# Four window-attention layers written out, with weight splitting, token loads and the first feed-forward group moved to earlier places

## The chip, the cores and the metric

The kernel runs on one core of one Trainium2 chip. The metric is the device time of one execution in microseconds (us); a run's time is the median of several executions. The engines are TensorE (PE in the profile, its weight loads PEld), VectorE (DVE), ScalarE (ACT), GpSimd (POOL) and SyncE (SP), which here only issues DMAs.

## The reference

A "macaron" block on 4096 tokens of 256 features in float32: a feed-forward stack at half weight, a causal attention, the same feed-forward stack again.

```python
x = x + 0.5 * _L0_ffn_ref(_layernorm(x), wqkv, q_scale, k_scale, wo, ln_g, ln_b, w1, b1, w2, b2)
x = x + _L0_attn_ref(_layernorm(x), wq, bq, wk, bk, wv, bv, wo, bo)
x = x + 0.5 * _L0_ffn_ref(_layernorm(x), ...)
```

`_L0_ffn_ref` is two layers (DEPTH = 2), each of this form, with WINDOW = 128, 8 heads of 64, and a hidden width of 682 (weights w1 256 x 1364, w2 682 x 256):

```python
def _layer(x, wqkv, qs, ksc, wo, lg, lb, w1, b1, w2, b2):
    q, k, v = jnp.split(shift_token(x) @ wqkv, 3, axis=-1)
    q, k = rotary_xpos(l2norm(q) * qs, l2norm(k) * ksc)
    x = x + local_attention(q, k, v) @ wo
    h = layernorm(shift_token(x)) * lg + lb
    a, g = jnp.split(h @ w1 + b1, 2, axis=-1)
    return x + (a * gelu(g)) @ w2 + b2
```

`shift_token` takes the second half of each token's features from the token before it. `_L0_attn_ref` is a causal attention with 16 heads of 16 over all 4096 tokens.

## The kernel before

The tokens stay in SBUF as `X` ("tokens" in the profile), 32 tiles of 128. The program is a row of blocks, each of them with one instruction stream for each of the five engines, and each ended by a barrier that all five, SP too, have to reach: `normalise_input`, then the stack `stack(0)`, whose two layers are one hardware loop `nc.Fori(0, DEPTH)` over `window_attention` and `mlp`, then `project_heads`, `causal_attention`, `project_out`, the stack again (`stack(1)`), and `join_output`. In the profiled execution the first attention lies from 29.9 to 491.7 us and its feed-forward from 492 to 714; the second pair follows until 1402, the third pair starts at 3428, the fourth at 4114.

The matrix products of the stack run on numbers that are split in two: a "high" part (ACT copies the float32 tile into an fp32r tile, which the profile calls CAST) and a "low" part (the tile minus its high part). Three products of parts make one product of float32 quality. So every weight is loaded raw, then split: `wqkv` and `wo` by ACT (L335, L337) and DVE (L406, L409) at the start of each attention block; `w1` and `w2` by ACT in step 31 of the attention (L303, L305) and by POOL after its last step (L452, L455).

**window_attention** (L111) is software-pipelined by hand. `stepped` (L65) calls a function `step` for steps -2 to 32, the middle ones in a hardware loop; in step s an engine works on tile s (`cur`), on the two tiles ahead (`nxt`, `nxt2`: turning the tokens by PE, qkv products, rotation) and on the tile behind (`prv`: transposing the probabilities at L233, o at L260, output projection at L279, `x_added` on DVE at L397). Step 32 has only `prv`, tile 31. SP loads each tile's shifted tokens (L173 to L177), then, after all tiles, the weights of the feed-forward (L185) and the tokens of its first group (L188, `load_shifted`, L76: four DMAs at L79, L80, L82, L83). DVE takes that group's statistics in step 31 (`token_statistics`, L86) and normalises it in step 32 (`layernorm_tokens`, L104).

**mlp** (L458) works on 8 groups of 4 tiles. At its start POOL clears two tiles (L652, L654), PE turns group 0 (L507), DVE copies it out of PSUM (L600), ACT and DVE split it (L557, L607). Then for each group and each of six chunks of hidden columns PE makes the two halves of h @ w1 (L523), ACT the gelu "gate" (L576), DVE the product u (L593), ACT and DVE its parts (L568, L614); within the group DVE takes the statistics of the next group and normalises it, PE turns it, and last come the products with w2 (L531). SP's stream there is:

```python
for dst, src in m.attention_weights(DEPTH - 1 - m.layer):
    nc.sync.dma_start(dst, src).then_inc(sem.w_attn_in, 16)
with sp.Fori(1, NG) as g:
    sp.wait_ge(sem.mhT_made, GT * (before + g))
    load_shifted(nc, m, sem, g)
```

`mlp_h` holds one group, so group g may be loaded only when group g-1 has been turned (`mhT_made`).

## Time and profile before

| | us |
|---|---|
| median of 3 runs | 4815.47 (4808.09 to 4825.4) |
| the profiled execution's own time | 4827.11 |
| its span in the trace | 4825.3 |
| PE busy | 4276.6 (89%) |
| DVE, ACT, POOL busy | 3781.4, 2700.6, 1357.0 |
| TensorE clock granted over the span | 0.944 of full speed |

The views below are of that one execution, whose own time is 11.6 us above the median of the runs. A timeline row gives the start, the length, the engine, the line in the kernel before, the operation with its output and input tiles, a count where equal rows follow each other, and in brackets how long the engine was idle ahead of it and what released it. "SPq" is a DMA issue on SP: its length is how long the issuing instruction held SP, not how long the data took.

### The profile page before, as it was taken

Reading aid. Unit: us, or ns where it says so; the run is one execution under the profiler, and the core shown is the slowest. Engines: PE = TensorE matmul, PEld = TensorE weight load, DVE = VectorE, ACT = ScalarE, POOL = GpSimd, SP = SyncE. Lnnn points to the kernel's source line nnn. Section 1 sums busy time; section 2 is a strip of 40 time slices with the busy share of each in tenths; the row PEclk is TensorE's granted clock in tenths of the full one; section 3 lists DMA queues with packets and bytes.
Section 4 is the critical chain, followed back from the end, with each engine's and each line's share of the span. In section 5 each row is a group of like instructions: output and inputs, shape, how many; then the busy total and the mean of one; then the engine's idle time right before and its main releaser. Section 6 shows DMA issues by size and latency. Waiting matters only on the chain. (4 is left out here: it accounts for less than half of the span.)

```text
span 4825.3 us, 102322 instructions
## 1 busy us (share of the span) xinstructions
PE 4276.6 (89%) x32768; PEld 2827.3 (59%) x32768; DVE 3781.4 (78%) x9022; ACT 2700.6 (56%) x5206; POOL 1357.0 (28%) x1285
## 2 busy tenths in 40 slices
PE   5998898997987499989989999998799979899897
PEld 4887777886864133333333333333588868688676
DVE  6999558997658598969878798984799955799855
ACT  5666335665323166757656676766366633566632
POOL 5666006664025000000000000001566610566500
PEclk9999999999999599979999899999899999999999
DMA  2001100001016302020220202001100110000102
GB/s 78 20 20 33 36 19 22 20 20 50 21 55 176 55 3 29 2 29 2 28 26 5 28 2 28 2 2 35 57 20 20 36 35 15 25 20 20 43 27 78
DMA packets 178538, 149.61 MB, mean 31 GB/s; under 512 B 22320, under 2 KB 173456, under 8 KB 176528
## 3 DMA queue, kind: packets, MB, share of 16 engines
q1 hardware_dynamic: 136144, 120.78, 10.7%
q10 hardware_dynamic: 42112, 25.17, 1.8%
q8 instruction: 165, 2.70, 0.2%
q14 instruction: 117, 0.96, 0.1%
HBM read 82.45 MB, written 29.88 MB: 23 GB/s over the span
## 5 line engine op out<-in xcount | busy, mean ns | idle before, releaser
L1233 ACT ACTIVATE d_probs<-d_st 128x1024 f32<-128x1024 f32 (+3 forms) x1152 | 1089.3, 956 | 564.0 <-PE d_st L1169 278.8
L1271 DVE TENSOR_REDUCE d_chunk_max<-d_s 128x1 f32<-128x512 f32 x1792 | 1150.2, 686 | 159.8 <-PE d_s L1133 150.2
L1133 PE MATMUL d_s<-d_k,d_q 48*128 48x512 f32 (+3 forms) x2304 | 590.6, 509 | 162.1 <-DVE d_chunk_max L1271 62.8
L1188 PE MATMUL d_o<-d_probs,d_v 128*32 128x256 f32 (+1 forms) x8704 | 725.3, 400 | 4.6 <-ACT d_sums L1227 1.9
L1133 PEld LDWEIGHTS d_s<-d_k,d_q 48*128 48x128 f32 x2304 | 228.6, 194 | 670.0 <-DVE d_chunk_max L1271 458.4
L323 ACT ACTIVATE probs_s<-scores_s,lowest_s 128x256 f32<-128x256 f32 x1024 | 508.2, 499 | 147.1 <-DVE lowest_s L365 147.1
L383 DVE TENSOR_SCALAR probs_s<-probs_s,rsum_s 128x256 f32<-128x256 f32 x1024 | 528.2, 577 | 9.0
L1164 PE MATMUL d_st<-d_q,d_k 50*128 50x512 f32 (+3 forms) x2304 | 465.2, 399 | 0.4 <-ACT d_probs L1233 0.4
L1314 POOL CAST d_max_parts<-d_neg_max 128x8 fp32r<-128x8 f32 x64 | 12.2, 191 | 1595.8 <-DVE d_neg_max L1276 1545.2
L365 DVE CUSTOM_DVE_ANT_0 scores_s<-ring_s,masks 128x256 f32<-128x256 f32 x1024 | 363.4, 420 | 124.2 <-PE ring_s L247 124.2
L439 POOL TENSOR_TENSOR rnorm_s<-ssq_s,minus_half 128x16 f32<-128x16 f32 x128 | 374.7, 2927 | 10.7
L576 ACT ACTIVATE gate_s<-ag_ps_s,b 128x512 f32<-128x512 f32 x192 | 132.2, 689 | 428.0 <-PE ag_ps_s L523 428.0
L1188 PEld LDWEIGHTS d_o<-d_probs,d_v 128*32 128x32 f32 x8704 | 175.8, 110 | 333.4 <-issue 208.9
L233 PE MATMUL ring_s<-ident,probs_s 128*128 128x128 f32 x2048 | 274.0, 282 | 98.0 <-DVE tokens L397 87.1
L195 PE MATMUL qkv_ps_s<-wqkv_high_s,hT_high_s 128*128 128x512 f32 x768 | 323.0, 421 | 25.8 <-DVE hT_low_s L353 25.8
L434 POOL TENSOR_TENSOR qk_s<-turned_s,crossed_s 128x512 f32<-128x512 f32 x128 | 163.5, 1277 | 620.5 <-DVE crossed_s L403 619.7
L523 PE MATMUL ag_ps_s<-mhT_high_s,w_high_s 128*128 128x512 f32 (+1 forms) x704 | 287.7, 409 | 43.9 <-DVE u_s L593 31.5
L317 ACT COPY probsT_s<-ring_s 128x512 f32<-128x512 f32 x512 | 264.6, 594 | 102.2 <-PE ring_s L233 102.1
L593 DVE SCALAR_TENSOR_TENSOR u_s<-ag_ps_s,b,gate_s 128x512 f32<-128x512 f32 x192 | 143.8, 749 | 221.0 <-ACT gate_s L576 219.1
L233 PEld LDWEIGHTS ring_s<-ident,probs_s 128*128 128x128 f32 x2048 | 225.4, 143 | 144.7 <-issue 85.4
L195 PE MATMUL qkv_ps_s<-wqkv_low_s,hT_high_s 128*128 128x512 f32 x768 | 307.7, 401 | 0.0
L195 PE MATMUL qkv_ps_s<-wqkv_high_s,hT_low_s 128*128 128x512 f32 x768 | 307.3, 400 | 0.0
(150 smaller groups left out, 8667.9 us busy)
## 6 DMA issues: line engine op xcount, KB each, us to landing
rope_raw_s<-in_rope_dram SPq DMA_DIRECT2D x128, 128.0 KB, 3.4
parts_dram<-c_partsT ACTq DMA_DIRECT2D x32, 512.0 KB, 3.5
d_q<-parts_dram SPq DMA_DIRECT2D x42, 256.0 KB, 11.4
d_k<-parts_dram SPq DMA_DIRECT2D x42, 256.0 KB, 16.1
h_s<-tokens SPq DMA_DIRECT2D x128, 64.0 KB
mlp_h_s<-tokens SPq DMA_DIRECT2D x32, 256.0 KB
h_s<-tokens SPq DMA_DIRECT2D x128, 63.5 KB
mlp_h_s<-tokens SPq DMA_DIRECT2D x32, 254.0 KB
```

The source lines that it names most:

```text
L195: mm = nc.tensor.matmul(qkv_ps[:, j], hT[high_or_low[0]][:, slot, c], w[high_or_low[1]][:, c, j * INNER:(j + 1) * INNER], start=(n == 0), ...
L233: mm = nc.tensor.transpose(ring[:, PT[n], (2 * i + b) * P:(2 * i + b + 1) * P], probs[:, 2 * n + i, b * P:(b + 1) * P], m.ident[:])
L323: nc.scalar.activation(probs[:, head], scores[:, head], ACT.Exp, bias=lowest[:, cur.slot, head:head + 1], scale=-1.0, accum_out=psum_row[: ...
L365: nc.vector.tensor_tensor_reduce(out=scores[:, head], in0=ring[:, SC[n // 2][i], n % 2 * 2 * P:(n % 2 + 1) * 2 * P], in1=mask, scale=1.0, ...
L383: nc.vector.tensor_scalar(probs[:, head], probs[:, head], rsum[:, cur.slot, head:head + 1], None, ALU.mult).then_inc(sem.probs_normal, 1)
L439: nc.gpsimd.tensor_tensor(rnorm[:, cur.slot], ssq[:, cur.slot], m.minus_half[:, 0:2 * WH], ALU.pow).then_inc(sem.rnorm_made, 1)
L523: mm = nc.tensor.matmul(ag_ps[0:rows, c % 2, half], w1[parts[0]][:, k, col:col + rows], hT_parts[parts[1]][:, k], start=(n == 0), stop=(n ...
L1133: nc.tensor.matmul(s_ps[:, (n + head) % BANKS, 0:w], q[rows(head, SROWS), b, t * P:(t + 1) * P], k[rows(head, SROWS), b, c * GW:c * GW + w ...
L1164: mm = nc.tensor.matmul(st[:, n % 2, head, col:GW], k[rows(head, MROWS), b, j * P:(j + 1) * P], q[rows(head, MROWS), b, g * GW + col:(g + ...
L1188: mm = nc.tensor.matmul(o_ps[32 * c:32 * c + 32, cols], vh[:, b, head, j0 + odd], probs[:, n % PROBS, head, cols], start=(j0 == 0 and half ...
L1233: nc.scalar.activation(probs[:, n % PROBS, :, col:GW], st[:, n % 2, :, col:GW], ACT.Exp).then_inc(exp_made, 1)
L1271: nc.vector.tensor_reduce(largest, s, AX.X, ALU.max).then_inc(s_read, 1)
```

## The change

1. The two layers of a stack are written out in Python instead of looped over in hardware, so that a layer can differ from the other.
2. The parts of `wqkv` and `wo` are made one block ahead, in five pieces (`attention_high` on ACT, `attention_low`): at the end of `normalise_input` for the first attention, in `project_out` for the third (all five high parts at ACT's start, two low parts on POOL in its step 1, three on DVE at the end), and in the last feed-forward group of the first layer for the second layer of each stack. All raw weights share one buffer, `w_raw`, so in `mlp` SP waits until w2 is split (`w2_split`) before it loads the attention weights.
3. The weights of the feed-forward are loaded behind the first two tiles' tokens at the start of the attention instead of at its end. ACT splits them in step -1; the low parts of w1 are made by DVE in step 31, those of w2 by POOL at the start of `mlp`.
4. Group 0 of the feed-forward is prepared wholly within the attention: statistics in step 30, normalisation in step 31, turning, copying and splitting in step 32.
5. Group 1's tokens are loaded by SP at the end of the attention block, when group 0 has been turned; SP's loop in `mlp` starts with group 2, behind the attention weights.

```diff
 def window_attention(nc, m, sem, before):
...
             for s in range(2):
                 load(s // 2, s % 2)
+            for dst, src in m.mlp_weights(m.layer):
+                nc.sync.dma_start(dst, src).then_inc(sem.w_mlp_in, 16)
             with sp.Fori(1, NT // 2) as pair:
                 for odd in range(2):
                     load(pair, odd)
-            for dst, src in m.mlp_weights(m.layer):
-                nc.sync.dma_start(dst, src).then_inc(sem.w_mlp_in, 16)
             sp.wait_ge(sem.x_added, 2 * before + GT)
             load_shifted(nc, m, sem, 0)
+            sp.wait_ge(sem.mhT_made, GT * (groups + 1))
+            load_shifted(nc, m, sem, 1)
...
+                if is_prv and not is_cur:
+                    pe.wait_ge(sem.qk_read, prv.count + 1)
+                    turn_group(nc, m, sem, pe, mlp_turned, groups)
...
                 if is_prv and not is_cur:
+                    for half in range(2):
+                        high_parts(nc, m, sem, act, half, groups)
                     high_sums(prv)
+                if is_nxt and not is_cur:
+                    act.wait_ge(sem.w_mlp_in, m.w_mlp_count(groups))
+                    for n, (k, cols) in enumerate(W1_PIECES):
+                        nc.scalar.copy(m.w1_parts[0][:, k, cols], m.w1[:, k, cols]).then_inc(sem.w1_high_made, 1)
+                    for chunks in W2_PIECES:
+                        nc.scalar.copy(m.w2_parts[0][:, chunks], m.w2[:, chunks]).then_inc(sem.w2_high_made, 1)
...
+                if is_cur and not is_nxt:
+                    layernorm_tokens(nc, m, sem, dve, groups)
+                    for n, (k, cols) in enumerate(W1_PIECES):
+                        dve.wait_ge(sem.w1_high_made, len(W1_PIECES) * layers + n + 1)
+                        nc.vector.tensor_tensor(m.w1_parts[1][:, k, cols], m.w1[:, k, cols], m.w1_parts[0][:, k, cols].bitcast(F32), ALU.subtract)
+                if is_nxt and not is_nxt2:
+                    token_statistics(nc, m, sem, dve, groups)
...
 def mlp(nc, m, sem, before, attention_next):
...
+            sp.wait_ge(sem.w2_split, len(W2_PIECES) * (layers + 1))
             for dst, src in m.attention_weights(DEPTH - 1 - m.layer):
                 nc.sync.dma_start(dst, src).then_inc(sem.w_attn_in, 16)
-            with sp.Fori(1, NG) as g:
+            with sp.Fori(2, NG) as g:
                 sp.wait_ge(sem.mhT_made, GT * (before + g))
                 load_shifted(nc, m, sem, g)
...
+            for n, chunks in enumerate(W2_PIECES):
+                pool.wait_ge(sem.w2_high_made, len(W2_PIECES) * layers + n + 1)
+                nc.gpsimd.tensor_tensor(m.w2_parts[1][:, chunks], m.w2[:, chunks], m.w2_parts[0][:, chunks].bitcast(F32), ALU.subtract).then_inc(sem.w2_split, 1)
...
-                with nc.Fori(0, DEPTH) as layer:
-                    m.layer = layer
-                    window_attention(nc, m, sem, (call * DEPTH + layer) * (NT // 2))
-                    mlp(nc, m, sem, (call * DEPTH + layer) * NG)
+            for layer in range(DEPTH):
+                m.layer, m.tag = layer, f"_s{call}{layer}"
+                window_attention(nc, m, sem, (call * DEPTH + layer) * (NT // 2))
+                mlp(nc, m, sem, (call * DEPTH + layer) * NG, layer + 1 < DEPTH)
```

The order of the instructions is shown at two places. SP, from the last loads of the attention into the feed-forward; the first four rows load group 0's tokens, L492 is where SP passes the barrier. Before:

```order
L79 DMA mlp_h_s<-tokens 128x4x128 [waits x_added]
L80 DMA mlp_h_s<-tokens 127x4x128
L82 DMA mlp_h_s<-zeros 1x16x8
L83 DMA mlp_h_s<-tokens 1x3x128
L115 UNCONDITIONAL_BRANCH
L492 UNCONDITIONAL_BRANCH [waits barrier_Pool_Activation_PE_DVE_SP_release]
L496 DMA wqkv<-in_wqkv_dram 128x2x1536
L496 DMA scales<-in_scales_dram 128x256
L496 DMA wo<-in_wo_dram 128x4x256
```

With the change (here `load_shifted` is L81 to L85, and the barrier is passed at L532):

```order
L81 DMA mlp_h_s<-tokens 128x4x128 [waits x_added]
L82 DMA mlp_h_s<-tokens 127x4x128
L84 DMA mlp_h_s<-zeros 1x16x8
L85 DMA mlp_h_s<-tokens 1x3x128
L81 DMA mlp_h_s<-tokens 128x4x128 [waits mhT_made]
L82 DMA mlp_h_s<-tokens 127x4x128
L84 DMA mlp_h_s<-tokens 1x16x8
L85 DMA mlp_h_s<-tokens 1x3x128
L164 UNCONDITIONAL_BRANCH
L532 UNCONDITIONAL_BRANCH [waits barrier_Pool_Activation_PE_DVE_SP_release]
L537 DMA w_raw<-in_wo_dram 128x4x256 [waits w2_split]
L537 DMA w_raw<-in_wqkv_dram 128x2x1536
```

Four more DMAs, those of group 1, stand between PE's turn of group 0 (`mhT_made`) and SP's barrier, and the attention weights wait for `w2_split`.

DVE, from the last probabilities of tile 31 (L383, with the change L430 in the rows just above the second piece) to the barrier; L397 (L451 with the change) adds the output projection to the tokens, of tile 30 first and of tile 31 last. Before:

```order
L380 RECIPROCAL rsum_s<-psum_row_s 128x4 [waits probs_made]
L383 TENSOR_SCALAR probs_s<-probs_s,rsum_s 128x256 [waits rsum_made]
L383 TENSOR_SCALAR probs_s<-probs_s,rsum_s 128x256 x3
L397 TENSOR_TENSOR tokens<-tokens,ring_s 128x256 [waits out_made]
L107 TENSOR_SCALAR mlp_h_s<-mlp_h_s,mlp_mv_s,mlp_rstd_s 128x256 [waits rstd_made]
L107 TENSOR_SCALAR mlp_h_s<-mlp_h_s,mlp_mv_s,mlp_rstd_s 128x256 x3
L375 TENSOR_TENSOR oT_low_s<-o_ps_s,oT_high_s 128x512 [waits oT_high_made]
L397 TENSOR_TENSOR tokens<-tokens,ring_s 128x256 [waits out_made]
L115 UNCONDITIONAL_BRANCH
L586 UNCONDITIONAL_BRANCH [waits barrier_Pool_Activation_PE_DVE_SP_release]
```

With the change (L109 normalises group 0, L436 makes w1's low parts, L126 and L142 copy and split the turned group):

```order
L109 TENSOR_SCALAR mlp_h_s<-mlp_h_s,mlp_mv_s,mlp_rstd_s 128x256 [waits rstd_made]
L109 TENSOR_SCALAR mlp_h_s<-mlp_h_s,mlp_mv_s,mlp_rstd_s 128x256 x3
L436 TENSOR_TENSOR w_low_s<-w_raw,w_high_s 128x693 [waits w1_high_made] x4
L451 TENSOR_TENSOR tokens<-tokens,ring_s 128x256 [waits out_made]
L126 TENSOR_SCALAR mhT_s<-qkv_ps_s,ln 128x256 [waits mhT_made,w_mlp_in]
L126 TENSOR_SCALAR mhT_s<-qkv_ps_s,ln 128x256 [waits mhT_made]
L142 TENSOR_TENSOR mhT_low_s<-mhT_s,mhT_high_s 128x2x256 [waits mhT_high_made] x2
L422 TENSOR_TENSOR oT_low_s<-o_ps_s,oT_high_s 128x512 [waits oT_high_made]
L451 TENSOR_TENSOR tokens<-tokens,ring_s 128x256 [waits out_made]
L164 UNCONDITIONAL_BRANCH
L618 UNCONDITIONAL_BRANCH [waits barrier_Pool_Activation_PE_DVE_SP_release]
```

The normalisation and the four subtractions on w1 have moved ahead of tile 30's `tokens` addition, and copying and splitting of group 0 ahead of tile 31's last two instructions.

## Rows read from the trace of the kernel before

**Rows 1.** Timeline of ACT, first gates of groups: start, length, instruction, idle before.

```profile
502.88 0.69 ACT L576 ACTIVATE gate_s<-ag_ps_s,b 128x512 f32<-128x512 f32 x1 [4.56 <-PE ag_ps_s L523]
...
537.88 0.69 ACT L576 ACTIVATE gate_s<-ag_ps_s,b 128x512 f32<-128x512 f32 x1 [5.96 <-PE ag_ps_s L523]
...
563.74 0.69 ACT L576 ACTIVATE gate_s<-ag_ps_s,b 128x512 f32<-128x512 f32 x1 [5.97 <-PE ag_ps_s L523]
...
4588.13 0.69 ACT L576 ACTIVATE gate_s<-ag_ps_s,b 128x512 f32<-128x512 f32 x1 [4.97 <-PE ag_ps_s L523]
...
4622.80 0.69 ACT L576 ACTIVATE gate_s<-ag_ps_s,b 128x512 f32<-128x512 f32 x1 [5.96 <-PE ag_ps_s L523]
```

**Rows 2.** Waits of DVE: who waited, for what, us in total, times, longest.

```profile
DVE mlp_stats_s L90 <- DMA mlp_h_s<-tokens: 55.3, 28, 9.1
```

**Rows 3.** Timelines of DVE and PE within the first feed-forward's group 0.

```profile
516.84 1.40 DVE L90 BATCH_NORM_STATS2 mlp_stats_s<-mlp_h_s 128x6 f32<-128x256 f32 x4 [9.12 <-DMA mlp_h_s<-tokens]
...
519.29 0.80 PE L523 MATMUL ag_ps_s<-mhT_high_s,w_high_s 128*128 128x512 f32 x1 [8.13 <-DVE u_s L593]
```

**Rows 4.** Timeline of SP's DMA issues, first feed-forward.

```profile
492.68 0.42 SPq L496 DMA_DIRECT2D wqkv<-in_wqkv_dram  x1
...
496.86 15.95 SPq L82 DMA_DIRECT2D mlp_h_s<-tokens  x1
...
526.27 0.71 SPq L79 DMA_DIRECT2D mlp_h_s<-tokens  x1
...
528.04 11.69 SPq L82 DMA_DIRECT2D mlp_h_s<-tokens  x1
539.87 0.75 SPq L83 DMA_DIRECT2D mlp_h_s<-tokens  x1
```

**Rows 5.** Timelines of SP and POOL where project_heads ends.

```profile
1584.25 1.35 SPq L1051 DMA_DIRECT2D d_k<-parts_dram  x3
...
1586.09 3.51 POOL L1304 MEMSET d_v<- 128x4096 f32 x1 [21.14 <-POOLq L757]
```

**Rows 6.** Timelines of DVE and POOL, last steps of attention.

```profile
465.90 1.40 DVE L90 BATCH_NORM_STATS2 mlp_stats_s<-mlp_h_s 128x6 f32<-128x256 f32 x4
469.20 6.62 POOL L452 TENSOR_TENSOR w_low_s<-w_s,w_high_s 128x693 fp32r<-128x693 f32 x4
474.52 5.80 DVE L383 TENSOR_SCALAR probs_s<-probs_s,rsum_s 128x256 f32<-128x256 f32 x4
...
481.49 0.41 DVE L397 TENSOR_TENSOR tokens<-tokens,ring_s 128x256 f32<-128x256 f32 x1
481.82 1.38 DVE L107 TENSOR_SCALAR mlp_h_s<-mlp_h_s,mlp_mv_s,mlp_rstd_s 128x256 f32<-128x256 f32 x4
...
1150.54 2.57 DVE L383 TENSOR_SCALAR probs_s<-probs_s,rsum_s 128x256 f32<-128x256 f32 x4
```

**Rows 7.** Timeline of PE, end of attention and start of feed-forward.

```profile
482.05 3.43 PE L233 MATMUL ring_s<-ident,probs_s 128*128 128x128 f32 x16 [5.83 <-DVE tokens L397]
...
497.79 0.79 PE L523 MATMUL ag_ps_s<-mhT_high_s,w_high_s 128*128 128x512 f32 x1 [2.94 <-DVE mhT_low_s L607]
```

**Rows 8.** Timelines of DVE, SP and PE, starts of the first two attentions.

```profile
29.92 0.61 SPq L173 DMA_DIRECT2D h_s<-tokens  x1
33.58 4.08 DVE L409 TENSOR_TENSOR wqkv_low_s<-wqkv,wqkv_high_s 128x1024 fp32r<-128x1024 f32 x4
37.99 0.54 SPq L173 DMA_DIRECT2D h_s<-tokens  x1
38.18 0.79 PE L195 MATMUL qkv_ps_s<-wqkv_high_s,hT_high_s 128*128 128x512 f32 x1 [1.62 <-DVE hT_low_s L353]
...
50.86 0.38 PE L210 MATMUL ring_s<-ident,h_s 128*128 128x128 f32 x2
...
714.61 0.56 SPq L173 DMA_DIRECT2D h_s<-tokens  x1
726.57 0.79 PE L195 MATMUL qkv_ps_s<-wqkv_high_s,hT_high_s 128*128 128x512 f32 x1 [5.47 <-DVE hT_low_s L353]
```

More of the change, by code:

```diff
@@ L34 @@
 HD = D // NH
+ATTENTION_PIECES = 5
+W2_PIECES = [slice(half * NC // 2, (half + 1) * NC // 2) for half in range(2)]
 SPLIT_PRODUCTS = [(0, 0), (0, 1), (1, 0)]
@@ L467, in ps @@
             return ctx.enter_context(nc.psum_tensor(name + m.tag, shape, dt))
-        X, hn = m.X, m.mlp_h
-        hT = sb("mhT", [P, KC, GW])
-        hT_parts = [sb("mhT" + n, [P, KC, GW], F32R) for n in ("_high", "_low")]
-        w1 = m.w1_parts
+        X, hT_parts, w1 = m.X, m.mhT_parts, m.w1_parts
+        layers = before // NG
         gate = sb("gate", [P, 2, GW])
@@ L535, in body @@
                 pe.wait_ge(sem.u_split, NC * count + NC - 2)
+                if not earlier:
+                    pe.wait_ge(sem.w2_split, len(W2_PIECES) * (layers + 1))
                 for t in range(2):
@@ L541, in body @@
                 pe.wait_ge(sem.u_split, NC * count + NC)
+                if not earlier:
+                    pe.wait_ge(sem.b2_row_set, layers + 1)
                 y_part(0, NC - 1).then_inc(sem.y_made, 1)
@@ L567, in u_high @@
                     act.wait_ge(sem.y_made, GT * count)
+                if c == NC - 1 and not earlier:
+                    act.wait_ge(sem.b2_row_set, layers + 1)
                 nc.scalar.copy(u_parts[0][0:w, c], u[0:w, c]).then_inc(sem.u_high_made, 1)
@@ L579, in body @@
                         u_high(c - 1, widths[c - 1], count, earlier)
+                    if not more and attention_next and c < ATTENTION_PIECES:
+                        attention_high(nc, m, sem, act, layers + 1, c)
                 u_high(NC - 1, widths[NC - 1], count, earlier)
@@ L613, in u_low @@
                     dve.wait_ge(sem.y_made, GT * count)
+                if c == NC - 1 and not earlier:
+                    dve.wait_ge(sem.u_cleared, 2 * layers + 2)
                 nc.vector.tensor_tensor(u_parts[1][0:w, c], u[0:w, c], u_parts[0][0:w, c].bitcast(F32), ALU.subtract).then_inc(sem.u_split, 1)
             dve.wait_ge(sem.w_mlp_in, m.w_mlp_count(before))
-            dve.wait_ge(sem.u_cleared, 2 * (before // NG) + 2)
-            for half in range(2):
-                copy_turned(half, before)
-            for half in range(2):
-                low_parts(half, before)
             def body(g, count, earlier, more):
@@ L631, in body @@
                         u_low(c - 1, widths[c - 1], count, earlier)
+                    if not more and attention_next and 1 <= c <= ATTENTION_PIECES:
+                        attention_low(nc, m, sem, dve, nc.vector, layers + 1, c - 1)
                 u_low(NC - 1, widths[NC - 1], count, earlier)
@@ L1462, in step @@
                     nc.gpsimd.tensor_tensor(base[:, a.slot], mid[:, a.slot], bias[:], ALU.add).then_inc(base_made, 1)
+                if exists(pair, odd, -1) and not exists(pair, odd, -2):
+                    for n in range(2):
+                        attention_low(nc, m, sem, pool, nc.gpsimd, DEPTH, n)
                 if exists(pair, odd, -2):
```

183 lines of the change are left out of this document (92 added, 91 removed).

## The prediction

> **What bounds the kernel now.** The table ahead of this comes first: PE is busy for 89% of the span, so most of the time is matrix work that this change leaves as it is, and only places where PE stands idle can give anything. The next view is the waits. DVE waited 55.3 us in 28 waits for the tokens of a feed-forward's next group, 9.1 us in the longest [rows 2]. Seven groups a layer in four layers are 28, so the question is which of them is long. The timelines of group 0 tell: DVE reaches the statistics of group 1, stands idle for 9.12 us until the tokens land, and since the same stream feeds PE with u, PE goes idle as well, for 8.13 us [rows 3]. How much of that is lost is read from the beginnings of the groups. From the first gate of group 0 to that of group 1 are 537.88 - 502.88 = 35.00 us, from group 1 to group 2 25.86, and in the last layer the first distance is 34.67 [rows 1]. So a layer loses 8.81 to 9.14 us there.
>
> SP's timeline has the cause: SP gives the load of group 1 behind the 2 MB of the next attention's weights, and the third DMA of the load holds SP for 15.95 us instead of the 11.69 that it holds SP in the next group [rows 4]. What comes before is as important. A load of a group in its quiet form, from its first DMA to the end of its fourth, takes 540.62 - 526.27 = 14.35 us of SP's own time [rows 4], although it moves half a megabyte only.
>
> **The change part by part.** All sums go against the profiled execution (4827.1 us of its own), 11.6 above the median of the runs; I take the difference off the median.
>
> *The stall of group 0 (step 5 of the change).* Group 1's tokens are there when the feed-forward begins, so the first distance should be that of a later group: 4 x (34.83 - 25.86), with the mean of the two layers shown, is **-35.9 us**. Late next is group 2, whose load goes behind the attention weights now. SP gives the weights when POOL has split w2, about 10 us into the block by my estimate (its clearing and 3.7 us, below), and the load of group 2 only after PE has turned group 1, about as late as before; in rows 4 the turn lies 33.6 us behind the weights' issue, here some 10 to 15. The weights held a load up by 4.3 us when it followed 4 us behind; I take 0, and up to 2 us a layer in the range.
>
> *The end of the attention (steps 3, 4 and 5).* Here the gain is partly paid back, and the order rows show where: SP's four DMAs for group 1 start when PE has turned group 0 and end before SP's barrier, and no engine goes on to the feed-forward before SP has arrived. I date that from the first layer's rows. The statistics now stand ahead of an addition to the tokens that PE's transposes follow: between 0 and their 1.40 us, I take 0.8. The scaling of the probabilities, 5.80 us beside POOL's work on w1 and 2.57 where POOL rests [rows 6], gets 3.2 shorter, because that work leaves POOL. DVE takes it over, and the normalisation too, both ahead of the addition L397: 1.38 for the latter, and for w1 4 x 693 = 2772 elements at the 4.08 / 3072 us of the subtraction L409 [rows 8], 3.7 us. The addition moves from 481.49 to 481.5 + 0.8 - 3.2 + 1.4 + 3.7 = 484.2. PE's 16 transposes follow it at about 0.5 us and take 3.43 [rows 7], the turn of group 0 some 1.3: it ends at 489.4. SP's load then ends at 503.9, and the first product of the feed-forward starts at about 504.4, where it started at 497.79 [rows 7]. That is +6.6 a layer, **+26.4 us**. All else in step 32 and in the setup that group 0 had in the feed-forward lies beneath these 14.35 us. Bounds: +3 if the DMAs hold SP less at the quiet end of a block, +8.5 if the turn comes two more us late.
>
> That SP's holding delays a barrier is to be seen elsewhere: at the end of one block SP issues until 1585.60, POOL had been idle for 21 us, and begins the next block at 1586.09 [rows 5]. The Trainium skill, "DMA: Bandwidth & Descriptors", section "Issuing engines are not separate DMA queues", says that the time on the sequencer to start a DMA is usually small relative to the DMA itself. By it the end of the attention would cost nothing and rival 1 would be the forecast; the 11.69 us of rows 4 speak against it here.
>
> *The beginnings of the attentions (step 2).* In the first attention the split was done beside the first token loads. PE's first qkv product came 38.18 - 29.92 = 8.26 us after SP's first load [rows 8]. Now the split lies before the barrier; ACT was done at about 29.5 and five pieces with the DVE tail take some 6.3, less what the barrier cost anyway: **+5.9**. In the second attention that distance was 726.57 - 714.61 = 11.96, the weights being late; now it should be 8.26 or so, **-3.7**, with ACT's later start there gone too. In the third, POOL gets two subtractions of 1024 elements in a block whose tail it paces, at the 6.62 / 2772 us of rows 6 2.45 each, of which I take 3.0, and DVE has three left at the end, 2.0: **+4.9**. The fourth is at par, **-0.9**. The splits within the last group of two feed-forwards cost ACT and DVE, which wait for PE there, 0.5 each: **+1**. Together +7.2, with bounds of 0 and +12.
>
> *Loops.* Written-out layers repeat the same instructions; I take 0. The skill, "Runtime: NRT & Kernel Launch", on instruction fetch, has taken branches stall and prefers unrolled code: a gain. The trace shows two jumps back in 4825 us, so any such gain is some microseconds and within the range.
>
> **Sum.** -35.9 + 26.4 + 7.2 = -2.3: 4827.1 becomes 4824.8, and against the median of 4815.5, **4813 us**. By the bounds (12 to 34 for the ends, 0 to 12 for the beginnings, 0 to 8 for group 2) that is -24 to +18; within it, ends far apart don't all fall the same way, and I give this case 4797 to 4827. A measurement of this kernel tells about 0.3% (14 us) from no change.
>
> **Rivals.**
> 1. *SP's load does not hold the barrier.* Then what ends the attention is the last tile's output. From the end of the last transposes to the first product there were 497.79 - 485.48 = 12.31 us [rows 7], about half of it group 0's setup, which now lies beneath the other half. PE would begin at 489.4 + 6.2 = 495.6, 2.2 earlier than before: 4 x -2.2 - 35.9 + 7.2 = -37.5, **4778 us**. Against it: rows 5, and in rows 4 the next DMA of SP always starts 0.1 us behind the end of the long one.
> 2. *The attention's own tokens come late (slower).* 2.1 MB of feed-forward weights are now issued ahead of tile 2's tokens, which SP gave 8.1 us into the attention and PE needed at 50.86 - 29.92 = 20.9 [rows 8]. A load that followed weights of this size landed, by rows 3 and 4, 516.84 - 495.0 = 21.8 us after its own first issue; tile 2's would land at about 8.1 + 2.4 + 21.8 = 32 and PE would lose some 8 to 11, say 8, in each layer. That is +32 on the sum: **4845 us**. ACT's split in step -1 waits for the same weights, with tile 1's squares behind it, and belongs to this case. Against it: that load is four times larger and most of its time is its own descriptors. It decides from 4.2 us lost a layer on: 4 x 4.2 - 2.3 is 0.3%.
> 3. *The change doesn't do what it says*: group 0 still waits, for w2's split or for group 1's statistics, and pays for SP's load as well: about -2 + 33, **4846 us**. Against it: w2's two subtractions are 1536 elements, 3.7 us at the rate of POOL's row in rows 6, and PE needs them only behind the first gates and products, some 15 us into the block.
>
> **How the numbers follow.** The forecast gets 0.69, rival 1 0.15, rival 2 0.12, rival 3 0.04. Of the forecast's share, 0.11 lies more than 14 us under the median before (quiet SP, a larger gain at the ends), 0.02 more than 14 us over it. Faster: 0.15 + 0.11 = 0.26; slower: 0.16 + 0.02 = 0.18, less 0.01 for a mild form of rival 2, 0.17; same 0.57. The range takes in rival 1 and the forecast's upper bound and leaves out rivals 2 and 3 but for their mild forms: 4776 to 4830.
>
> **What would show it.** In the changed profile DVE's waits for `mlp_h` should lose about 32 of their 55 us, and the first gates of groups 0 and 1 stand 26 us apart in all four layers. SP's fourth DMA of group 1 should end within half a microsecond of the other engines' first work in the feed-forward, with 8 to 10 us of PE idleness ahead of it, released by the barrier. If PE has begun while SP still issues, rival 1 holds; if PE waits for `h_s` or `qkv` in steps -1 and 0 of the attentions for more than 4 us, rival 2. I am wrong if the feed-forward begins before +3 or after +9 us of its old place, or if the beginnings of the attentions cost over 12 us in sum.

## The result and the profile after

The changed kernel takes 4792.9 us in the median of 10 runs (4764.9 to 4813.9), the kernel before, run beside it, 4823.5 (4808.1 to 4837.1). The ratio is 0.9938 with a 95% interval of 0.9914 to 0.9961: about 30 us faster, between 19 and 41. That is beyond the 14 us that I took for no change, and 20 us below the 4813 that I forecast, within the range. The 4813 was reckoned from a median of three runs, 4815.5; from the 4823.5 of the ten, the forecast change of -2.3 us makes 4821, 28 us above what came.

The profiled execution after is shorter still, a span of 4773.5 us against 4825.3. The page, parts 0 and 1 (span; engine, busy us, share, instructions):

```profile
span 4773.5 us, 101318 instructions
...
PE 4244.7 (89%) x32768; PEld 2819.3 (59%) x32768; DVE 3767.3 (79%) x9036; ACT 2697.8 (57%) x5204; POOL 1334.7 (28%) x1271
```

To see how much of these 52 us belongs to the change, the trace is cut at marks that both kernels have: SP's first token load of a layer, PE's first qkv product, the end of DVE's last addition in the attention, PE's first product of the feed-forward, the first gates of its groups, its last addition. Sums over the four layers unless one stretch is named, each the difference of two timeline starts or ends:

| stretch | before, us | after, us | difference |
|---|---|---|---|
| start to first token load | 29.9 | 35.4 | +5.5 |
| first token load to first qkv product | 36.9 | 29.6 | -7.3 |
| first qkv product to the attention's last addition | 1816.5 | 1815.3 | -1.2 |
| last addition to first product of the feed-forward | 24.4 | 35.3 | +10.9 |
| from there to the first gate of group 1 | 160.3 | 123.0 | -37.4 |
| first gate of group 1 to the last addition | 703.8 | 695.0 | -8.8 |
| change of layer, twice | 1.5 | 0.6 | -1.0 |
| project_heads | 183.1 | 184.6 | +1.5 |
| causal attention | 1750.6 | 1730.4 | -20.2 |
| project_out and its neighbours, to the third layer's first load | 91.3 | 98.6 | +7.3 |
| behind the last layer | 26.8 | 25.7 | -1.1 |

The causal attention, which the change doesn't touch, is the second largest entry. Its windows (the stretch; its length; busy us and instructions of PE, PEld, DVE, ACT, POOL; granted clock; DMA share; GB/s), before:

```profile
1586.10:3336.70 1750.60, 1598.32 (x14140) 614.61 (x14140) 1437.52 (x3009) 1121.23 (x1216) 38.89 (x145) 0.92 0.12 15
```

and after:

```profile
1569.90:3300.30 1730.40, 1579.18 (x14140) 608.65 (x14140) 1438.00 (x3009) 1121.16 (x1216) 38.88 (x145) 0.93 0.12 15
```

The counts of instructions and DVE's and ACT's busy times are alike; only PE's busy time and the granted clock differ, 0.92 and 0.93. Among the other runs of this study the same stretch lay between 1717 and 1761 us at granted clocks of 0.91 to 0.93, whatever was edited. So these 20 us are this execution's and not the change's; without them the table gives -32 us, which fits the medians. From here on stretches are compared, and spans only where all runs are meant.

The first gates of group 0 to 2 after (timeline of ACT), the rows that answer to [rows 1]:

```profile
510.59 1.28 ACT L606 ACT_TABLE_LOAD   x1 [17.22 <-PE ag_ps_s L555]
511.88 0.69 ACT L606 ACTIVATE gate_s<-ag_ps_s,b 128x512 f32<-128x512 f32 x1
...
536.11 0.69 ACT L606 ACTIVATE gate_s<-ag_ps_s,b 128x512 f32<-128x512 f32 x1 [5.97 <-PE ag_ps_s L555]
...
561.30 0.69 ACT L606 ACTIVATE gate_s<-ag_ps_s,b 128x512 f32<-128x512 f32 x1 [5.89 <-PE ag_ps_s L555]
```

From group 0 to 1 it is 24.23 us where it was 35.00, and in the other layers 24.2 too. DVE's waits for `mlp_h` [rows 2], 55.3 us before, are gone from the list. Group 0 pays in another place: the first gate comes 6.76 us behind PE's first product, 5.09 before, and 1.28 us of that is ACT's table load, which now stands behind the wait for PE. From group 1 to 2 it is 25.19 us, 0.67 less than before, which I had not foreseen.

The end of the attention after, in the first layer: DVE's last addition, SP's load of group 1, the first work of POOL and PE behind the barrier:

```profile
495.98 0.42 DVE L451 TENSOR_TENSOR tokens<-tokens,ring_s 128x256 f32<-128x256 f32 x1 [1.77 <-PE ring_s L328]
490.68 0.71 SPq L81 DMA_DIRECT2D mlp_h_s<-tokens  x1
491.43 0.78 SPq L82 DMA_DIRECT2D mlp_h_s<-tokens  x1
492.26 11.14 SPq L84 DMA_DIRECT2D mlp_h_s<-tokens  x1
503.44 0.76 SPq L85 DMA_DIRECT2D mlp_h_s<-tokens  x1
504.93 0.53 POOL L669 MEMSET u_high_s<- 128x512 f32 x1 [32.58 <-POOLq L164]
505.12 0.77 PE L555 MATMUL ag_ps_s<-mhT_high_s,w_high_s 128*128 128x512 f32 x1 [9.18 <-PEq L164]
```

This is the pattern of [rows 5]. DVE is done at 496.40, SP holds out until 504.20, POOL and PE begin 0.7 and 0.9 us later, and PE has lost 9.18 us. SP's third DMA is the long one again.

The wait also costs more than its length, which neither the forecast nor the theories of the experiments had. The views below give, as above, a stretch, its length, busy us and instructions of PE, PEld, DVE, ACT and POOL, the granted clock, the DMA share and GB/s. The first two are of the changed kernel: from PE's first product to the first gate, and the first twelve products of that alone. The third is the way from the first product to the first gate in the kernel of the experiment with the early turn (below), where PE had stood still for only 0.96 us:

```profile
505.12:511.88 6.76, 6.76 (x19) 5.42 (x20) 0.00 (x0) 1.28 (x1) 4.92 (x5) 0.62 0.04 11
505.12:510.20 5.08, 5.08 (x12) 4.06 (x13) 0.00 (x0) 0.00 (x0) 4.75 (x5) 0.50 0.01 4
498.65:503.05 4.40, 4.40 (x19) 3.61 (x20) 0.00 (x0) 1.29 (x2) 4.07 (x5) 1.00 0.01 2
```

The same 19 products take 6.76 and 4.40 us. Behind the 9.18 us without work the first twelve ran at a granted clock of 0.50, the lower of TensorE's two levels (1.2 GHz); behind 0.96 us all ran at 1.00 (2.4 GHz). Over the four layers the way to the first gate is 26.1 us in the changed kernel and 17.6 in the other, 8.5 us that SP's hold costs on top of the wait: in the first four experiments below, in none of which SP's hold ends the block, the way is 4.4 us in every layer. The kernel before started at a low clock too (0.52 to 0.57 on that way), so against it nothing is lost there. What sets the clock was not tried.

### The profile page after: what moved, and what is told of

It reads as the page before. It is cut to its first block and busy times, and to the rows that moved or that the text cites. A ratio compares the mean times of both kernels' runs of the same rounds, so it can differ in the third digit from the quotient of the medians.

```text
span 4773.5 us, 101318 instructions
## 1 busy us (share of the span) xinstructions
PE 4244.7 (89%) x32768; PEld 2819.3 (59%) x32768; DVE 3767.3 (79%) x9036; ACT 2697.8 (57%) x5204; POOL 1334.7 (28%) x1271
## 3 DMA queue, kind: packets, MB, share of 16 engines
q1 hardware_dynamic: 136144, 120.78, 10.7%
## 5 line engine op out<-in xcount | busy, mean ns | idle before, releaser
L430 DVE TENSOR_SCALAR probs_s<-probs_s,rsum_s 128x256 f32<-128x256 f32 x1024 | 505.9, 556 | 9.0
L488 POOL TENSOR_TENSOR rnorm_s<-ssq_s,minus_half 128x16 f32<-128x16 f32 x128 | 375.5, 2934 | 10.7
```

Source lines behind the costliest of these rows:

```text
L430: nc.vector.tensor_scalar(probs[:, head], probs[:, head], rsum[:, cur.slot, head:head + 1], None, ALU.mult).then_inc(sem.probs_normal, 1)
L488: nc.gpsimd.tensor_tensor(rnorm[:, cur.slot], ssq[:, cur.slot], m.minus_half[:, 0:2 * WH], ALU.pow).then_inc(sem.rnorm_made, 1)
```

## The experiments

Ten kernels were run, each beside the kernel before. "Gates 0 to 1" is the distance of the first gates of groups 0 and 1.

### Who ends the block

> Edit: the changed kernel, with group 1's four token DMAs as SP's first work inside the feed-forward instead of as its last work inside the attention. Theory 'SP ends the block' (SP, held by the third of the four DMAs, is the last engine at the barrier): from the end of DVE's last addition in the attention to the first product of the feed-forward, 8.7 to 9.0 us in the changed kernel, about 1 us is left. The tokens then land some 14 us after the block's start while the statistics were taken 10.2 us after the first product, so the distance of the first gates of groups 0 and 1 grows from 24.2 to 27 to 29 us. Net -4 us a layer, -16 us, about 4777 us. Rival 'entering the block is slow for another reason' (branch, code, PE's queue): the 8.7 us stay, the stall of 3 to 5 us a layer comes on top, about 4808 us.

```diff
-            sp.wait_ge(sem.mhT_made, GT * (groups + 1))
-            load_shifted(nc, m, sem, 1)
...
+            load_shifted(nc, m, sem, 1)
             sp.wait_ge(sem.w2_split, len(W2_PIECES) * (layers + 1))
```

Measured: 4777.2 us, ratio to before 0.9911 (0.9877 to 0.9945). First layer, PE's first product and DVE's waits for the tokens:

```profile
498.34 0.47 PE L554 MATMUL ag_ps_s<-mhT_high_s,w_high_s 128*128 128x512 f32 x1 [0.93 <-PEq L164]
...
DVE mlp_stats_s L92 <- DMA mlp_h_s<-tokens: 32.7, 4, 8.3
```

DVE's last addition ended at 497.86: the 8.7 us are down to 0.48, and 0.47 in the three other layers. That settles who ended the block. The stall was larger than expected, gates 0 to 1 at 32.3 to 33.9 us: the tokens landed 16.3 us after the first of the four DMAs, 2.8 after the end of the last, where I had taken 14. DVE also asked for them earlier, since the first gate came 4.39 us behind the first product, at a granted clock of 1.00, instead of 6.76. By its stretches this version gains about 1 us a layer on the changed kernel, not the 4 of the theory; that its median meets the 4777 us expected is luck.

> Edit: the changed kernel, with the order of the four DMAs of every group load turned round: the two small ones (half a KB and 1.5 KB) first, then the two of a quarter of a megabyte. Theory 'queue': the small third DMA holds SP for 10.4 to 11.6 us because the two large ones ahead of it fill SP's queue; then the small ones take below 1 us each, nothing stands behind the large ones, SP reaches its barrier some 3 to 4 us after the turn, and from DVE's last addition to the first product 1 to 3 us are left instead of 8.8; tokens land as late as before, so the first gates of groups 0 and 1 move apart by 2 to 4 us. Net -4 to -6 us a layer, about 4770 to 4777 us. Rival 'form': the small DMA is slow by itself (its 512 bytes are written as 16 pieces of 8 elements): it holds SP for over 10 us as the first of four too, the 8.8 us stay, and the time stays at about 4793 us.

```diff
+    nc.sync.dma_start(h[0:1, 0, P:D], before_group).then_inc(sem.mh_in, 16)
+    nc.sync.dma_start(h[0:1, 1:GT, P:D], X[P - 1:P, bass.ds(g * GT, GT - 1), P:D]).then_inc(sem.mh_in, 16)
     nc.sync.dma_start(h[:, :, 0:P], X[:, bass.ds(g * GT, GT), 0:P]).then_inc(sem.mh_in, 16)
     nc.sync.dma_start(h[1:P, :, P:D], X[0:P - 1, bass.ds(g * GT, GT), P:D]).then_inc(sem.mh_in, 16)
-    nc.sync.dma_start(h[0:1, 0, P:D], before_group).then_inc(sem.mh_in, 16)
-    nc.sync.dma_start(h[0:1, 1:GT, P:D], X[P - 1:P, bass.ds(g * GT, GT - 1), P:D]).then_inc(sem.mh_in, 16)
```

Measured: 4765.4 us, 0.9861 (0.9831 to 0.9890). SP's four DMAs of group 1, PE's first product, DVE's statistics:

```profile
491.69 0.60 SPq L82 DMA_DIRECT2D mlp_h_s<-tokens  x1
492.33 0.76 SPq L83 DMA_DIRECT2D mlp_h_s<-tokens  x1
493.13 0.72 SPq L84 DMA_DIRECT2D mlp_h_s<-tokens  x1
493.89 0.75 SPq L85 DMA_DIRECT2D mlp_h_s<-tokens  x1
497.54 0.47 PE L555 MATMUL ag_ps_s<-mhT_high_s,w_high_s 128*128 128x512 f32 x1 [0.93 <-PEq L164]
...
509.83 1.41 DVE L92 BATCH_NORM_STATS2 mlp_stats_s<-mlp_h_s 128x6 f32<-128x256 f32 x4 [4.39 <-DMA mlp_h_s<-tokens]
```

The same four transfers hold SP for 2.95 us in all instead of 13.52. The small DMA takes 0.60 us where nothing large precedes it, so its 11 us were not its own: "queue" holds and "form" falls. What comes next is held instead: SP's first DMA of the attention weights, given at 502.86, takes 3.02 us, where it takes 0.41 in the changed kernel. The tokens land no earlier (18.1 us after the first DMA), so DVE waits 4.39 us and gates 0 to 1 are 28.2 to 28.8. The Trainium skill, "Perfetto Trace Analysis", section "DMA Instruction — HWDGE (DVE, Sync)", has the sequencer free for its next instruction only when a DMA's descriptors (its list of single transfers) have been generated, and the DMA engines beginning earlier if more are generated than the buffer holds. By that account each large DMA would hold SP for itself; in the changed kernel the large ones held SP for 0.71 and 0.78 us and the small one behind them for 11.14, so the trace bears out that an issuer is held, but puts the hold on the DMA that comes behind. The Trainium skill's rule weighed in the prediction, that the time on the sequencer to start a DMA is usually small relative to the DMA, holds in this order, with 2.95 us of SP against 18.1 to the landing; in the other order the four DMAs took 13.52 us of SP.

> Edit: the changed kernel, with PE's turn of group 0 ahead of tile 31's transposes in step 32 instead of behind them (it needs only the normalised tokens, which DVE has ready some 3 us before the addition that the transposes wait for). Theory 'SP ends the block': SP starts group 1's load some 6 to 7 us earlier and the same 13.5 us of it end 6 to 7 us earlier; from DVE's last addition to the first product 1.5 to 3 us are left of 8.8, and no wait for group 1's tokens comes back; -6 to -7 us a layer, about 4765 to 4770 us. Rival 'PE was the one that mattered' (the turn in front delays the transposes and the last tile): the last addition comes 1 us later, and 7 to 9 us stay.

```diff
+                if is_prv and not is_cur:
+                    pe.wait_ge(sem.qk_read, prv.count + 1)
+                    turn_group(nc, m, sem, pe, mlp_turned, groups)
                 if is_prv:
                     for n in range(WH // 2):
                         pe.wait_ge(sem.probs_normal, WH * prv.count + 2 * n + 2)
```

(The same three lines are taken away behind the transposes.) Measured: 4749.3 us, 0.9850 (0.9820 to 0.9880). PE's turn, SP's last DMA, DVE's last addition, PE's first product:

```profile
482.17 1.31 PE L118 MATMUL qkv_ps_s<-ident,mlp_h_s 128*128 128x128 f32 x8 [1.32 <-DVE mlp_h_s L109]
...
496.35 0.76 SPq L85 DMA_DIRECT2D mlp_h_s<-tokens  x1
...
497.72 0.42 DVE L451 TENSOR_TENSOR tokens<-tokens,ring_s 128x256 f32<-128x256 f32 x1 [1.74 <-PE ring_s L328]
...
498.65 0.47 PE L555 MATMUL ag_ps_s<-mhT_high_s,w_high_s 128*128 128x512 f32 x1 [0.96 <-PEq L164]
```

With the turn 7.2 us earlier SP is done at 497.11 and DVE at 498.14, and the end of the attention costs 0.5 us (1.3 in the third layer). No wait for tokens comes back: gates 0 to 1 stay at 24.2. The last addition is 1.1 to 2.0 us later in three layers, counted from the first qkv product, so there is something in the rival, but not 7 us. By the stretches the version gains 38 us on the changed kernel: 32.6 at the barrier and 8.5 from the first product to group 1's gate, at the granted clock of 1.00 shown above, less 3.3 in the attentions. The theory had 24 to 28, without the clock. Same four DMAs, same hold of 11 us: it cost only because of where it lay.

> Edit: the changed kernel with its step 5 undone: group 1's tokens are loaded inside the feed-forward behind the attention weights, as in the kernel before; all else stays as changed. Theory 'step 5 trades one wait for another': the end of the attention falls from 8.8 us to about 0.5 us, and the first gates of groups 0 and 1 move from 24.2 to 38 to 42 us apart, since the weights themselves now wait about 5 us for w2's split and the load lands some 24 us into the block; with the first product 1.2 to 2.4 us nearer to the first gate, a layer loses 4 to 8 us against the changed kernel, +16 to +32 us, about 4810 to 4825 us, hardly better than the kernel before. Rival 'the stall was not the tokens': the distance stays below 30 us, and the time falls by 20 us.

```diff
-            sp.wait_ge(sem.mhT_made, GT * (groups + 1))
-            load_shifted(nc, m, sem, 1)
...
                 nc.sync.dma_start(dst, src).then_inc(sem.w_attn_in, 16)
+            load_shifted(nc, m, sem, 1)
```

Measured: 4835.3 us, 1.0023 (1.0000 to 1.0045). DVE's waits for the tokens:

```profile
DVE mlp_stats_s L92 <- DMA mlp_h_s<-tokens: 76.2, 4, 19.2
```

The end of the attention is down to 0.47 us, as expected. But there are four waits of 19 us: gates 0 to 1 are 44.3 to 44.6 us, more than the 42 I set as the upper end, and the time lies above the 4810 to 4825 expected. Without step 5 the rest of the change is worth nothing or a little less: the weights' later place makes the old stall twice as long, and step 5 removes that and the old one.

### Where the unforeseen gains came from

> Edit: the kernel before, with nothing changed but the two layers of a stack written out in place of the hardware loop. Theory 'written-out code is worth nothing by itself': the third DMA of a group load keeps holding SP for 11.7 to 11.8 us, later groups stay at 25.5 us each with DVE waiting about 1.2 us for the tokens in each, the change of layer gets about 0.5 us shorter twice, and the second attentions keep their late weights: about 4822 us. Rival 'constants instead of registers make the loads shorter': the third DMA falls to 10.7 us and later groups to 25.2 us as in the changed kernel, -8 us, about 4815 us.

```diff
-                with nc.Fori(0, DEPTH) as layer:
-                    m.layer = layer
+                for layer in range(DEPTH):
+                    m.layer, m.tag = layer, f"_s{call}{layer}"
                     window_attention(nc, m, sem, (call * DEPTH + layer) * (NT // 2))
                     mlp(nc, m, sem, (call * DEPTH + layer) * NG)
```

Measured: 4807.2 us, 0.9964 (0.9939 to 0.9989), 5 to 29 us faster. The loads keep their 11.8 us and the groups their 25.4 to 25.9, so both halves of what I had written are off: it is not worth nothing, and not for shorter loads. The second attention begins so (SP, ACT, PE):

```profile
712.46 0.56 SPq L173 DMA_DIRECT2D h_s<-tokens  x1
712.47 1.04 ACT L335 CAST wo_high_s<-wo 128x1024 fp32r<-128x1024 f32 x1 [8.33 <-PEq L462]
719.84 0.79 PE L195 MATMUL qkv_ps_s<-wqkv_high_s,hT_high_s 128*128 128x512 f32 x1 [0.92 <-DVE hT_low_s L353]
```

Before, ACT's first work there came 3.3 us after SP's, and was a table load (timeline of ACT):

```profile
717.92 1.28 ACT L335 ACT_TABLE_LOAD   x1 [12.12 <-issue]
```

From SP's first load to PE's first qkv product it is 7.4 us now, 11.96 before [rows 8], with the split at the same place as before. Over the four layers that stretch loses 7.2 us by writing out alone, as much as the whole change loses there (7.3). The second layer's late start was therefore not late weights. The Trainium skill, "Runtime: NRT & Kernel Launch", section "Instruction fetch mechanics", says that a taken branch whose target is not at hand stalls the fetch; ACT's idleness ahead of 717.92 has "issue" as its end and fits, but in the fourth layer ACT's same table load came 0.05 us after SP's first load, so a stall at the jump is not shown for each. The table load itself is gone from all four starts.

> Edit: the kernel before, with nothing changed but the place of the tile of a group's tokens in SBUF: 32 bytes further on, so that it begins at a multiple of 64 bytes as it does in the changed kernel (a second pad behind it keeps all else at its old remainder). Theory 'place': the loads of the later groups are shorter in the changed kernel because their destination lies at a multiple of 64 bytes; then the third DMA holds SP for 10.7 instead of 11.8 us here too, DVE's wait of about 1.2 us for a later group's tokens goes, and the distance of the first gates of later groups falls from 25.5 to 25.2 us: about -0.4 us for each of 24 groups, -8 to -10 us, some 4815 us. Rival 'neighbours' (something else of the changed kernel, the shared raw buffer or the order in the feed-forward): the hold stays at 11.7 to 11.8 us and the time at that of the kernel before.

```diff
+                sb("pad", [P, 8])
                 m.mlp_h = sb("mlp_h", [P, GT, D])
+                sb("pad_behind", [P, 8])
```

> Edit: the kernel before, with the tile of a group's tokens at a multiple of 128 bytes (as in the changed kernel) instead of 64 (as in the run on its place). Theory 'place, and finer': the third DMA holds SP for 10.7 us as in the changed kernel, where a multiple of 64 gave 11.4 and the old place 11.8; the groups stay at 25.2 us. Rival 'the rest of the hold comes from elsewhere' (what else is in flight, the number of loads behind each other): the hold stays at 11.4 us.

The first pad has 24 elements there instead of 8. The tokens' tile begins 32 bytes behind a multiple of 64 in the kernel before, at a multiple of 128 in the changed one. SP's third DMA (count: shortest/median/longest ns), before:

```profile
L82 SPq DMA_DIRECT2D mlp_h_s<-tokens x28: 11660/11790/15947, 496.9 to 4740.3; - x28
```

in the changed kernel:

```profile
L84 SPq DMA_DIRECT2D mlp_h_s<-tokens x28: 10441/10741/11143, 492.3 to 4690.0; - x28
```

at a multiple of 64, with DVE's waits:

```profile
L82 SPq DMA_DIRECT2D mlp_h_s<-tokens x28: 11243/11379/15382, 496.7 to 4711.3; - x28
...
DVE mlp_stats_s L90 <- DMA mlp_h_s<-tokens: 39.5, 28, 8.3
```

and at a multiple of 128:

```profile
L82 SPq DMA_DIRECT2D mlp_h_s<-tokens x28: 10551/10680/14375, 497.8 to 4728.0; - x28
...
DVE mlp_stats_s L90 <- DMA mlp_h_s<-tokens: 26.1, 4, 6.6
```

So 11.8, 11.4 and 10.7 us by the place of the tile alone (what lies behind it moves by 64 and 128 bytes too), the last equal to the changed kernel's; "place" holds. The waits show what it is worth: 28 before, and only the four of group 0 with the finer place. The groups fall to 25.2 us with the 64 bytes already, -2.4 us a layer or -9.4 in all from group 0's gate on; with the finer place it is -15.8, since group 0's own wait gets shorter as well. The times can't tell that: 4816.6 us, 0.9994 (0.9974 to 1.0015), and one run of 4814.7.

### What the split ahead cost

> Edit: the changed kernel, with the split of the attention weights of the first layer of each stack back at the start of its attention block, beside the first token loads (all of it by ACT and DVE; the splits in the last feed-forward group stay, and SP waits for the split before it loads the feed-forward weights into the shared buffer). Theory 'the split was hidden there and is exposed now': the first attention's loads start at 29.9 us instead of 35.4, the block before the third attention is 5 to 6.5 us shorter, and the first product comes 8.3 us after the first load instead of 7.4: about -9 to -10 us, some 4783 us. Rival 'the feed-forward weights get late instead': they are issued about 6 us later, ACT's split in step -1 waits for them and the second tile's squares behind it, and 3 to 5 us a stack come back: about 4790 us.

```diff
+            if m.layer == 0:
+                for n in range(ATTENTION_PIECES):
+                    attention_high(nc, m, sem, act, layers, n)
             stepped(act, step, -2, NT)
```

(DVE gets the low parts in the same way, `normalise_input` and `project_out` lose both, and SP waits for `w_split` ahead of the feed-forward weights.) Measured: 4786.0 us, 0.9904 (0.9870 to 0.9937). SP's first load and PE's first qkv product:

```profile
29.69 0.61 SPq L220 DMA_DIRECT2D h_s<-tokens  x1
...
37.23 0.79 PE L245 MATMUL qkv_ps_s<-wqkv_high_s,hT_high_s 128*128 128x512 f32 x1 [0.92 <-DVE hT_low_s L405]
```

The first layer starts 5.7 us earlier than in the changed kernel, `project_out` takes 92.35 instead of 98.62 us, and from load to product it is 7.54 us, as it is with the split ahead. So in the first layers of the stacks the split had been hidden beneath the token loads, and putting it ahead of a barrier cost 12 us and gave nothing. The times alone can't tell it: 4786.0 is 7 us under the changed kernel, and the intervals of the two ratios overlap. The rival didn't come: the attentions took no longer.

### All of it

> Edit: the changed kernel with four things put together: the small DMAs of a group load first, the turn of group 0 ahead of tile 31's transposes, the first layers' weight splits back at the start of their attentions, and a gelu on one element at the start of the feed-forward so that ACT's table load does not wait behind PE's first products. By the theories each gives its own part: end of the attention 0.5 us instead of 8.8; gates of groups 0 and 1 24.5 to 26 us apart with no wait for tokens; the first gate 1.3 us earlier; 12 us from the two starts. Together -33 - 12 - 5 + 4 = -46 us on the changed kernel, about 4747 us. Rival: SP's hold is not gone but moved to the attention weights, or later groups wait for their tokens by 0.5 us each; then about 4760 us.

```diff
             act.wait_ge(sem.w_mlp_in, m.w_mlp_count(before))
+            nc.scalar.activation(table[:, 0:1], m.b1[0:1, 1, 0:1], ACT.Gelu)
```

(beside the edits shown above; `table` is a new tile of 64 bytes.) Measured: 4738.9 us, 0.9827 (0.9802 to 0.9853), with 24 short waits for later groups' tokens, 20.9 us.

> Edit: the run of all four parts without the turned order of the DMAs: large ones first, the turn of group 0 early, the first layers' splits at the start of their attentions, the early table load. Theory: with the turn early, SP's 13.5 us end about when the last addition does, so the order of the DMAs no longer matters at the barrier (0.5 to 1.5 us), and the later groups lose the short waits that the turned order had (0.87 us in 24 groups): the same time as the run of all four or 2 to 5 us less, 4735 to 4740 us. Rival 'SP still holds the end': 2 to 3 us a layer at the barrier, 4745 to 4750 us.

Measured: 4720.3 us, 0.9779 (0.9738 to 0.9821), four runs between 4718.7 and 4722.6. PE's first product of the first layer, then of the second layer ACT's table load, PE's first product and ACT's first gates of groups 0 and 1:

```profile
495.87 0.77 PE L564 MATMUL ag_ps_s<-mhT_high_s,w_high_s 128*128 128x512 f32 x1 [0.93 <-PEq L164]
...
1160.50 1.28 ACT L600 ACT_TABLE_LOAD   x1 [3.20 <-PEq L164]
...
1160.68 0.47 PE L564 MATMUL ag_ps_s<-mhT_high_s,w_high_s 128*128 128x512 f32 x1 [0.93 <-PEq L164]
...
1163.74 0.69 ACT L616 ACTIVATE gate_s<-ag_ps_s,b 128x512 f32<-128x512 f32 x1 [1.75 <-PE ag_ps_s L564]
...
1188.58 0.69 ACT L616 ACTIVATE gate_s<-ag_ps_s,b 128x512 f32<-128x512 f32 x1 [5.90 <-PE ag_ps_s L564]
```

The first product comes 0.48 us after the last addition, and in the second layer the first gate 3.06 us after the first product, where the changed kernel needed 6.84. Of these 3.8 us the early table load gives 1.3; the other 2.4 are the clock, since with the early turn alone it was 4.39 already. In the first layer, where the granted clock was 0.50 from 495.87 to 501.37, it is 5.50. The waits for tokens are gone. It is the fastest version, some 105 us under the kernel before and 73 under the changed one. Its profiled execution is 56.0 us shorter than that of the changed kernel, with the causal attention alike (1730.0 and 1730.4), and the stretches give 55: the end of the attention -33.4, the starts -12, from the first product to group 1's gate -8.7, the later groups -8.0, and the attentions themselves +7.2. The later groups came down from 25.2 to about 24.9 us. PE's rows place it: between the gates of groups 2 and 7 of the second layer the products with w2 take 8.54 us a group (8.47 in the run of all four), and 8.79 or 8.80 in every other kernel here. The small DMAs first, the early turn and the split at the start each left 8.79 alone, so what remains is the gelu on one element or the place of its tile and of those behind it. Which of the two, and why, is open.

## Why the prediction was right, and where it was off

**The mechanism.** The forecast's two main steps both happened: the stall of group 0 went, and SP's holding of the barrier took part of it back. Rival 1 is excluded by the rows at 495.98 to 505.12 and by the run with the load inside the feed-forward. The range held, but by luck: beside the kernel before the change is -30.6 us where the sum's own bounds were -24 to +18, and the range reached down to 4776 only to take in rival 1, which did not happen. The chances were worse, with 0.57 on no measurable change and 0.26 on what came, a clear gain. Term by term the stretches give -37.4 for the stall, +9.7 for the end of the attention, +4.5 for the beginnings and -8.8 for the later groups, -32 us in all; the forecast had -35.9, +26.4, +7.2 and nothing.

**The stall.** I had -35.9; from the first product to group 1's gate it is -37.4. The step was right, the closeness in part luck: the two gates moved together by 42.2 us, to 24.2 apart where I had taken the 25.86 of a later group, and the first gate fell back by 4.8, mostly by the table load.

**The end of the attention** is the term that was mis-sized: +26.4 forecast, +9.7 measured (10.9 behind the last addition, -1.2 ahead of it), although +3 was the lower bound per layer and it came to 2.4. By my own sign (wrong if the feed-forward begins before +3 us) this term was wrong. The rows of DVE and PE in step 31 and 32 after, which answer to [rows 6] and [rows 7]:

```profile
478.62 1.14 DVE L430 TENSOR_SCALAR probs_s<-probs_s,rsum_s 128x256 f32<-128x256 f32 x4
...
479.90 1.14 DVE L430 TENSOR_SCALAR probs_s<-probs_s,rsum_s 128x256 f32<-128x256 f32 x4
480.96 1.38 DVE L109 TENSOR_SCALAR mlp_h_s<-mlp_h_s,mlp_mv_s,mlp_rstd_s 128x256 f32<-128x256 f32 x4
482.25 3.25 DVE L436 TENSOR_TENSOR w_low_s<-w_raw,w_high_s 128x693 fp32r<-128x693 f32 x4
485.41 0.41 DVE L451 TENSOR_TENSOR tokens<-tokens,ring_s 128x256 f32<-128x256 f32 x1
485.97 3.65 PE L281 MATMUL ring_s<-ident,probs_s 128*128 128x128 f32 x16 [5.78 <-DVE tokens L451]
489.41 1.24 PE L118 MATMUL qkv_ps_s<-ident,mlp_h_s 128*128 128x128 f32 x8
```

Counted from the first qkv product, the addition L451 comes at 442.49 us; before, L397 came at 443.31 (481.49 - 38.18). It is 0.8 earlier where I had it 2.7 later. The scaling takes 1.14, not 2.57: I had taken the row at 1150.54 for the undisturbed price, but it is of the step before, and POOL, which I had at rest there, worked until 1152.19. The subtractions on w1 took 3.25, not 3.7. The statistics' 0.8 us was more than made good: the scaling's first row comes 0.6 us earlier, counted in the same way, and ACT's 4.3 us of splits, behind which PE had waited for ACT in that step, have left it; I had not credited that. And SP's load took 13.52 us, not 14.35. Together 4 us a layer.

**The later groups** were missing from the sum: -8.8 us. The tile's new place makes the loads 1.1 us shorter, and DVE had waited 0.8 to 1.2 us for each, 0.9 in the mean. I had read [rows 2] for its longest wait only; the other 24 waits, 21.4 us of the 55.3, stood in the same row.

**The beginnings** came to about +4.5 where I had +7.2 (5.5 + 7.3 for the split ahead, -7.3 and -1.0 for the starts): the right size for the wrong reason in the second layer. I had put its 3.7 us down to late weights; writing out the loop does it, which I had costed at 0.

**Rival 2** didn't happen, by little. ACT's split did wait for the feed-forward weights, for 3.11 us, first attention after (SP's first load, PE's first product, ACT's split, PE's turn of tile 2):

```profile
35.39 0.61 SPq L220 DMA_DIRECT2D h_s<-tokens  x1
42.92 0.79 PE L243 MATMUL qkv_ps_s<-wqkv_high_s,hT_high_s 128*128 128x512 f32 x1 [0.92 <-DVE hT_low_s L400]
...
51.89 1.44 ACT L374 CAST w_high_s<-w_raw 128x693 fp32r<-128x693 f32 x2 [3.11 <-DMA b<-in_b_dram]
...
57.21 0.38 PE L258 MATMUL ring_s<-ident,h_s 128*128 128x128 f32 x2
```

ACT was released 16.5 us after the first load. PE turned tile 2 at +21.8, 0.9 us later than before [rows 8], where the rival had 8 (in the other layers it was earlier than before), and the stretch from the first product to the last addition grew in no layer. **Rival 3** falls with the gates.

## What to carry to other kernels

An instruction stream that only issues DMAs is part of every barrier: before a load is put at the end of a block, ask how long its issue holds the issuer, and start it as early as its buffer is free. Within a load put small transfers ahead of large ones if the issuer is awaited; if it is not, this can cost, as here, where with everything else in place the small ones first left 24 waits of 0.9 us and the large ones first none. Where PE stands idle at a barrier, read the granted clock of what follows too: here the products behind the wait ran at half of it. And a wait that occurs 28 times is worth reading beyond its longest: 24 of these were one small cause.

## What was not expected of the hardware

- A DMA of half a KB held SP for 10.4 to 11.8 us behind two of a quarter of a megabyte, and for 0.60 us ahead of them.
- The wait at the barrier made the products behind it slower: the first 19 took 6.76 us behind 9.18 us of idleness and 4.40 behind 0.96, at granted clocks of 0.62 and 1.00.
- The place of a destination tile changed the time of the same transfers: 11.8 us at 32 bytes beyond a multiple of 64, 11.4 at a multiple of 64, 10.7 at one of 128. Why is open.
- Written-out layers gained 0.36% (0.11 to 0.61). By the stretches 7.2 us of that lie in the starts of the attentions, 1.0 in the two changes of layer.
- The causal attention varied by 44 us between executions with the same instructions, at granted clocks of 0.91 to 0.93; what sets the clock there was not tried.
